# Per-pair comparisons with their own signals, and VectorE's register loads moved behind the second half's comparisons, in a graph kernel

### What does this kernel compute?

```python
h = relu(layernorm(x))
t = silu(silu(radial @ W1 + b1) @ W2 + b2) @ W3 + b3    # 256 weights for each edge
m0, m1 = messages(h[src], edge_attr_4, t)                # per edge, 8 + 24 values
x = x + segment_sum(m, dst) / 4 + self_part(h)
h = relu(layernorm(x))
x = x + segment_sum(h[src], dst) / max(degree, 1)
```

### What was edited?

The comparisons for a half, two instructions over four tiles, become four over two tiles each (lane and key of the first pair, then of the second). Each increments its signal, and TensorE waits for a pair's own signals instead of the half's. VectorE's register loads at the start of a step stand behind `cur` and the second half's comparisons instead of ahead of them.

```diff
@@ -484,9 +484,9 @@
             def count_pairs(g, half, first_step):
 
                 pairs = (2 * half, 2 * half + 1)
-                pe.wait_ge(lanes_ready, 2 * g + half + 1)
-                pe.wait_ge(keys_ready, 2 * g + half + 1)
                 for pair in pairs:
+                    pe.wait_ge(lanes_ready, 4 * g + pair + 1)
+                    pe.wait_ge(keys_ready, 4 * g + pair + 1)
                     if not (first_step and pair < 2):
                         pe.wait_ge(shared_staged, 4 * g + pair - 1)
                     for t in (2 * pair, 2 * pair + 1):
@@ -865,13 +865,13 @@
 
                 if not first_step:
                     dve.wait_ge(counts_ready, 4 * g + 2 * half - 2)
-                for to, n, table, ready in ((oh_a, P, lane_table, lanes_ready),
-                                                  (oh_k, KEYS, key_table, keys_ready)):
-                    nc.vector.tensor_tensor(
-                        to[:, half, :, :].rearrange("p t (m d) -> p t m d", d=2),
-                        iota_k[:, 0:n].rearrange("p (m d) -> p m d", d=2).unsqueeze(1).to_broadcast((P, TH, n // 2, 2)),
-                        table[:, bass.ds(g * TG + half * TH, TH), :].unsqueeze(2).to_broadcast((P, TH, n // 2, 2)),
-                        ALU.is_equal).then_inc(ready, 1)
+                for t in (0, 2):
+                    for to, n, table, ready in ((oh_a, P, lane_table, lanes_ready), (oh_k, KEYS, key_table, keys_ready)):
+                        nc.vector.tensor_tensor(
+                            to[:, half, t:t + 2, :].rearrange("p t (m d) -> p t m d", d=2),
+                            iota_k[:, 0:n].rearrange("p (m d) -> p m d", d=2).unsqueeze(1).to_broadcast((P, 2, n // 2, 2)),
+                            table[:, bass.ds(g * TG + half * TH + t, 2), :].unsqueeze(2).to_broadcast((P, 2, n // 2, 2)),
+                            ALU.is_equal).then_inc(ready, 1)
 
             def vector_times_direction(g, slot, use, first_step):
 
@@ -960,16 +960,16 @@
 
             def step(g, slot, use, first_step, last):
 
+                if not last:
+                    if not first_step:
+                        dve.wait_ge(places_ready, 2 * g - 1)
+                    current(g + 1, slot + 1)
+                lanes_and_keys(g, 1, first_step)
                 if first_step:
                     late, now, before = None, bases_of(mybir.EngineType.DVE, 0, 2), None
                 else:
                     bases = bases_of(mybir.EngineType.DVE, 4 * g - 4, 6)
                     late, now, before = bases[2:4], bases[4:], bases[0]
-                if not last:
-                    if not first_step:
-                        dve.wait_ge(places_ready, 2 * g - 1)
-                    current(g + 1, slot + 1)
-                lanes_and_keys(g, 1, first_step)
                 def late_counts(k):
                     if k % 2 == 0:
                         add_shared(g - 1, 2 + k // 2, late[k // 2])
```

### What does the profiler show before the change?

The page is one execution under the profiler, slowest core; times in us unless marked ns, Lnnn a source line. Parts: engine busy times, 40 slices in busy tenths (PEclk is TensorE's granted clock), DMA queues, the critical chain, the costliest instruction groups (busy, mean ns, idle before and its releaser), DMA issues.

```text
span 1087.0 us, 26617 instructions
## 1 busy us (share of the span) xinstructions
PE 930.5 (86%) x5807; PEld 419.7 (39%) x5807; DVE 927.8 (85%) x2358; ACT 739.8 (68%) x3068; POOL 793.3 (73%) x812
## 2 busy tenths in 40 slices
PE   5788888988898888888988888888789888988878
PEld 2333333433343333333433333333333333333338
DVE  7788888889888988898889888888888898888784
ACT  4476766767676767676777676676667777777760
POOL 7777777777777777777777777777777777777720
PEclk9899999999999999999999999999899999999999
DMA  5111111111111111111111111111111111111101
GB/s 104 17 21 20 19 17 19 18 18 17 19 19 17 18 19 19 19 17 19 19 19 17 19 19 18 18 19 18 18 19 19 19 17 19 19 19 17 17 6 18
DMA packets 69136, 21.79 MB, mean 20 GB/s; under 512 B 53806, under 2 KB 67104, under 8 KB 69104
## 3 DMA queue, kind: packets, MB, share of 16 engines
q0 software_dynamic: 25792, 13.26, 8.2%
q1 hardware_dynamic: 43312, 8.15, 4.1%
HBM read 20.52 MB, written 0.81 MB: 20 GB/s over the span
## 4 chain that ended last, share of the span: by engine, by line
DVE 35%; issue 26%; POOL 19%; DVEq 10%; PE 7%; ACT 1%; DMA 1%; POOLq 0%; SPq 0%; ACTq 0%
POOL h_src L395 19%; DVE hot L870 7%; DVE work L907 6%; DVE counts L941 6%; DVEq L271 5%; DVE t L925 4%; DVE agg_sb L948 2%; DVE hv_sh L882 2%; PE ps L575 2%; PE ps L511 2%; PE ps L503 1%; DVEq L941 1%; PE ps L480 1%; DVE cur L862 1%; DVE work L932 1%
## 5 line engine op out<-in xcount | busy, mean ns | idle before, releaser
L395 POOL DMA_INDIRECT h_src<-h_table,idx_sb x790 | 775.0, 981 | 240.7 <-issue 237.4
L503 PE MATMUL ps<-work,hot 128*40 128x344 f32 x1616 | 275.9, 461 | 1.2 <-ACT hot L665 0.4
L480 PE MATMUL ps<-w_sb,y 64*128 64x256 f32 x1616 | 212.0, 383 | 0.0
L658 ACT ACTIVATE hot<-iota_w,cur 128x40 f32<-128x40 f32 x808 | 200.5, 331 | 0.0
L907 DVE TENSOR_TENSOR work<-ps,lhs 128x768 f32<-128x768 f32 x202 | 192.3, 952 | 8.9 <-PE ps L503 8.7
L912 DVE TENSOR_TENSOR work<-ps,lhs 128x768 f32<-128x768 f32 x202 | 191.1, 946 | 0.0
L677 ACT ACTIVATE lhs<-h_src,sh_sb 128x32 f32<-128x32 f32 x808 | 182.3, 312 | 0.0
L626 ACT ACTIVATE y<-ps,b_sb 128x256 f32<-128x256 f32 x202 | 84.6, 470 | 139.7 <-PE ps L436 139.7
L686 ACT CAST counts<-ps 128x275 f32 x404 | 162.0, 401 | 11.0 <-PE ps L493 5.6
L480 PEld LDWEIGHTS ps<-w_sb,y 64*128 64x128 f32 x1616 | 156.8, 192 | 16.2
L870 DVE TENSOR_TENSOR hot<-iota_k,key_table 128x1200 f16<-128x1200 f16 x202 | 156.7, 776 | 0.0
(11 more groups left out here) (134 smaller groups left out, 798.3 us busy)
## 6 DMA issues: line engine op xcount, KB each, us to landing
h_src<-h_table,idx_sb POOLq DMA_INDIRECT x790
packed<-rad SPq DMA_DIRECT2D x101, 32.0 KB
idx_sb<-src SPq DMA_DIRECT2D x101, 4.0 KB
sh_sb<-sh SPq DMA_DIRECT2D x101, 16.0 KB
counts<-src SPq DMA_DIRECT2D x1, 404.0 KB, 3.3
counts<-dst SPq DMA_DIRECT2D x1, 404.0 KB, 3.9
counts<-first SPq DMA_DIRECT2D x1, 404.0 KB, 5.1
h_table<-counts SPq DMA_DIRECT2D x1, 400.0 KB, 4.7
```

What stands on the lines that cost most here:

```text
L395: nc.gpsimd.indirect_dma_start(to, None, table, bass.IndirectOffsetOnAxis(ap=idx_sb[:, slot, t:t + 1], axis=0)).then_inc(sources_landed[sl ...
L480: m = nc.tensor.matmul(tpw_ps[:, half, t * NTP:(t + 1) * NTP], y2[q, slot % 2, edges:edges + P], w3_sb[q, :], start=False, stop=(k == 1))
L503: m = nc.tensor.matmul(agg_ps[t % 2 * UPPER:t % 2 * UPPER + WG, :], oh_w[:, t, :], terms[:, t, 0:MV], start=(t < 2), stop=(t >= TG - 2))
L658: m = nc.scalar.activation(oh_w[:, t, :], iota_w[:, :], ACT.Abs, scale=-1.0, bias=cur[:, slot % 4, t:t + 1])
```

### How long did it take before?

| | |
|---|---|
| median of the timed runs | 1093.2 us |
| the profiled execution | 1088.93 us, span 1087.0 us |
| granted TensorE clock | 0.987 |
| busy: PE, DVE, ACT, POOL | 930.5 (86%), 927.8 (85%), 739.8 (68%), 793.3 (73%) us |
| stretch 280 to 530 us: POOL busy | 190.57 us in 196 gathers, of 250 us |
| the same stretch: DVE busy | 219.89 us |
| last gather on POOL ends | about 1041 us |
| L870, `lane_table`, 128x512 f16, x202 | 85.6 us, 424 ns each |

### What was expected?

The prediction took GpSimd's gathers and the issue gaps ahead of them to bound the kernel, 1016 us of the span of 1087. It summed 1093 - 2 (last groups) - 5 (shorter gathers) = 1086 us, range 1072 to 1100 us.

### Did it help?

Run time stayed within half a per cent, down by 0.33%.

The changed kernel takes 1088.93 us (median of 20 runs, 1087.01 to 1091.09); the kernel before takes 1091.35 us (median of 20 runs, 1088.35 to 1105.17). The ratio is 0.9967, with a 95% interval of 0.9952 to 0.9981: a third of a per cent faster. The profiled execution took 1089.62 us, span 1087.8 us, granted TensorE clock 0.986; so the two profiled executions, 1088.93 us before and 1089.62 us after, show no gain at all. They are single executions, and 19 of the 20 timed executions of the kernel before took longer than its profiled one.

What follows compares the result with a forecast made beforehand.

Steps and rivals of the forecast that it cites:

- GpSimd's gathers as the pace: Whole span: 790 gathers of 775.0 us and gaps of 240.7 us fill 1016 of 1087 us on GpSimd.
- VectorE stands close behind, and gains a few tenths of a microsecond per group: VectorE, each group: busy about 9.1 us against about 10.25 us of gathers; gains a few tenths of a microsecond at best.
- the 0.4 to 0.9 us that the prediction gave the move: VectorE's gap ahead of `cur`: register loads go behind executing comparisons, closing 0.4 to 0.9 us of 0.93 us per group.
- The four extra instructions: VectorE's split comparisons: some 0.06 to 0.16 us fixed cost each, 0.25 to 0.6 us per group.
- VectorE spends the gain waiting: VectorE, each group: the few tenths of a microsecond gained at best are spent waiting for gathers.
- Perhaps 2 us on the last groups: End of the kernel: only the last groups profit from VectorE's gain, perhaps 2 us.
- Pieces half as long hold the gathers up for less, 5 us: Gathers beside comparisons: if comparisons hold them up, half-length pieces save perhaps a fifth of some 32 us, 5 us.
- The two terms that were to bring 7 us: Whole kernel: 2 us from the last groups and 5 us from gathers held up less by shorter comparisons.
- The strongest way to the slower side: VectorE: loads stay exposed, extra instructions add 0.5 us, passing 10.25 us per group; about 1130 us; over 2% slower had 0.10.

### Why was the prediction right, and where two of its terms failed?

The prediction named 1086 us, within 2% of before, with GpSimd's gathers as the pace. The measured time is 1088.93 us against 1091.35, ratio 0.9967.

**The main cause of the small outcome: GpSimd issues one gather after another with 0.30 us between them, and its chain of gathers does not get shorter.** 790 gathers take 775.3 us after the change and 775.0 before, the gaps between them 240.7 us in both. Across four kernels in which VectorE keeps up, the profiled time is the gathers' sum plus 313.2 to 314.3 us. When all comparisons were cut to 16 columns, VectorE lost 153 us of work and the gathers 24.9 us, and the kernel took 1063.98 instead of 1088.93 us, 25.0 us less. That GpSimd sets the pace was right and is shown.

**VectorE stands close behind, and gains a few tenths of a microsecond per group: right.** Its pace while it catches up went from 9.87 to 9.67 us per group. Moving the loads alone brought 9.47 us, so the move gains some 0.4 us and the split takes back 0.2 us. In the other order the split alone gives 10.24 us, 0.37 us slower, and the move then gains 0.57 us. Both gains lie in the 0.4 to 0.9 us that the prediction gave the move. The four extra instructions were put at 0.25 to 0.6 us per group; busy time rose by 0.30 us, or 74 ns for each extra instruction. The Trainium skill, VectorE: DVE Perf Modes, section "The TRN2 errata — SBUF-src ops pay a fixed extra latency per instruction", has 58 cycles at 0.96 GHz as the fixed part in its table, an estimate of 60 ns by that page, and says that about 150 cycles were measured for a single instruction, an estimate of 156 ns. The trace has a figure near each: 74 ns of busy time, and 148 ns in the records, which overlap (424 and 776 ns whole, 286 and 462 ns for half the columns).

**VectorE spends the gain waiting: right.** It starts some 23 us behind the gathers, catches up by group 40 instead of group 64, and then runs at the gathers' 10.2 us. With SyncE fetching one tile in eight, so that GpSimd no longer limited, the same change took 1081.09 to 1066.09 us: the gain that the gathers hide is 15 us, 1.4%.

**"Perhaps 2 us on the last groups": wrong.** The step took VectorE's better pace to reach the end. In both profiled executions VectorE is 2.3 to 2.4 us behind the gathers at group 96, the last gather ends at 1041.3 us before and 1041.8 after, and the rest takes 45.7 and 46.0 us. Even the kernel before had made up its lag by then, so there was none left to save.

**"Pieces half as long hold the gathers up for less, 5 us": the mechanism is right, the size was too large.** A gather that starts inside a comparison waits for what is left of it, less 0.13 us, so the longest stretch did halve, from 0.61 to 0.30 us above 0.945 us. But 202 gathers start inside a comparison after the change and 133 before, and the stretch in all came out as 23.9 us against 25.5: 1.6 us, not 5, and other stretches made up for it in the profiled sums (775.3 against 775.0 us). The term had the shorter pieces and left out that more gathers would meet one. How many do depends on how the two engines' steps fall against each other, which the move changes too: with the loads moved and the comparisons whole, 173 gathers start inside a comparison, with 32.3 us of stretch. That profiled execution had 782.1 us of gathers and took 1096.43 us, 4.0 us over the median of its kernel. By the medians the move alone changes nothing that is clear of noise (1092.42 us, ratio 1.0017, 0.9999 to 1.0035), and with the loads moved in both, the shorter pieces are worth 0.5%. Why the engines' steps fall worse with the move alone stays open.

Where the measured 0.3% comes from is argued and not shown. The two terms that were to bring 7 us go with 2.4 us by the medians, and the profiled pair differs by 0.7 us the other way. As the time follows the gathers' sum, the medians would go with about 777.4 us of gathers before and 774.6 us after; this is an estimate, the median less the 313.9 and 314.3 us by which the two profiled times exceed their gathers. That makes a gather sum some 3 us smaller the likely reason, the way the prediction said but at half its size, and no trace of a median execution was there to show it.

**The strongest way to the slower side** was that the loads stay exposed while the extra instructions push VectorE past the gathers, 1130 us. It did not happen in the change, where only some 0.35 us of plain issue per group is seen ahead of the products, but it is real: with the comparisons split and the loads left ahead of them, the kernel took 1116.09 us (ratio 1.0211), as VectorE stayed 26 to 28 us behind the gathers to the end.

### What carries over to other kernels?

Add up one engine's operations and its plain issue gaps: if they fill the stretch, only what changes their lengths or their number moves the time, and a faster neighbour merely waits. Then ask whether the neighbour catches up before the end. Here VectorE was some 4% quicker than the gathers, so being quicker still was worth nothing, and it had much to lose by being slower: 0.37 us per group more on VectorE (10.24 for 9.87 us) cost 2.1%, 0.4 us less brought nothing. Judge the parts of a change together, for here one part alone lost 2.1%, the other alone nothing, and both together won 0.3%.

### What did the hardware show that was not expected?

Two-input comparisons of VectorE stretch gathers that GpSimd starts beside them, and by an amount that can be read off the timeline. In every trace a gather that starts while a comparison runs ends later by what is left of the comparison, less 0.13 us, within 0.02 us. The few that start in its first 0.04 us are the exception and keep their length. In the kernel before this holds for 88 gathers, with up to 0.61 us beside a comparison of 0.78 us, and after the change for 137, with up to 0.30 us beside one of 0.46 us. This is how it looks when the gather waits until the comparison has all but ended. With every comparison cut to 16 columns and 0.17 us, 65 gathers start inside one and none is stretched, and a gather takes 950 ns on average instead of 981.

Two kinds of overlap cost nothing. A gather that starts inside a product (L907, L912; one input in PSUM, the other in SBUF) keeps its length, in all 262 cases of the kernel before. So does a gather beside which the comparison starts later, in all 159 cases. One of each, from the timelines of GpSimd and VectorE before:

```profile
600.41 0.95 DVE L907 TENSOR_TENSOR work<-ps,lhs 128x768 f32<-128x768 f32 x1
600.92 0.94 POOL L395 DMA_INDIRECT h_src<-h_table,idx_sb  x1 [0.30 <-issue]
...
608.92 0.95 POOL L395 DMA_INDIRECT h_src<-h_table,idx_sb  x1 [0.30 <-issue]
...
609.52 0.43 DVE L870 TENSOR_TENSOR hot<-iota_k,lane_table 128x512 f16<-128x512 f16 x1
```

The Trainium skill, SBUF — State Buffer, section "Who interferes with whom", says that a VectorE instruction with two inputs in SBUF contends with a GpSimd instruction that reads SBUF. The gather takes its indices from `idx_sb`, and the comparisons and the products above agree. The additions to `counts` have two inputs in SBUF as well, of 25 columns, and stretch no gather by more than 0.04 us; `hv_sh` (L882, two inputs in SBUF, 192 columns) stretches some by up to 0.13 us. The same section reports that `tensor_tensor` did not stall DMAs in a probe and infers as the reason that generating them needs the write side; for these indirect DMAs the measurement decides otherwise.
